# W1 and W2 of a leaf side by side in one table, brought to the slot by one copy on Pool

## The chip, the cores and the metric

The kernel runs on one core of one Trainium2 chip. The metric is the device time of one execution in microseconds (us). The core has five engines that run side by side, each with its own queue of instructions: TensorE (PE, with its weight loads PEld), VectorE (DVE), ScalarE (ACT), Pool (GpSimd) and SyncE (SP), which here only issues DMAs. They wait for each other through semaphores.

## The reference

```
x = x + cross_attention(layernorm(x), ctx)       # 8 batches, 512 rows, 256 columns, 16 heads
x = x + fff_attention(layernorm(x))
```

The second line is the part that matters here. For each of three branches q, k and v:

```
for _ in range(4):                                # a tree of 15 nodes, 16 leaves
    score = <row, node_w[cur]> + node_b[cur]
    cur = 2 * cur + 1 + (score >= 0)
leaf = cur - 15
hidden = relu(row @ w1[leaf] + b1[leaf])          # 256 -> 64
out = hidden @ w2[leaf] + b2[leaf]                # 64 -> 256
```

and then one softmax attention of 512 by 512 per batch over the q, k and v so found. Each of the 4096 rows goes to one leaf of 16 per branch.

## The kernel before

There are three stages. The attention stage takes the 8 batches in turn, and beside them ranks the rows of earlier batches by leaf and scatters them into a sorted buffer in HBM (`sorted_in`), so that each slot of 128 rows holds rows of one leaf only. A branch has 47 slots, so there are 141 in all. The leaf stage multiplies each slot by its leaf's weights. The final stage gathers the rows back and computes the softmax attention.

The leaf stage takes the slots in 71 pairs (the last has one slot), slot `a` = 0 or 1 of pair `p`. For each pair:

- SyncE loads the 256 sorted rows into `y_in` (L1379, 8 pairs deep) and stores the result `o_out` of an earlier pair (L1386).
- TensorE turns the rows (L1500), runs the first layer with `w1s` (L1510), and for the pair before it the second layer with `w2s` (L1519) and the bias (L1523). Its order in one step is: turn pair p, second layer of p - 2, first layer of p - 1. The first layer waits for `weights_set`, which says that Pool has brought the weights of the pair.
- ScalarE copies the turned rows out of PSUM (L1436) and applies Relu (L1444), once a pair. VectorE copies the result out (L1470).
- Pool brings the weights. For each slot it loads the leaf's number from `leaf_of` into a register (L1414, TENSOR_LOAD, with two register instructions behind it). Then it computes an address and copies 128 columns of W1 from `work` into `w1s` (L1417), and computes another and copies 256 columns of W2 from `w2q`, `w2k` or `w2v` into `w2s` (L1419). The slot buffers are four pairs deep (DEEP), so before pair p Pool waits for the second layer of pair p - 4 (`l2_full`). After the second slot's last copy it signals `weights_set`.

Pool also issues indirect DMAs between pairs: the last batch's scatters for k and v behind pairs 4, 7, 10, 13, 17, 21, 25 and 29 (L346), and the first gathers of the final stage behind pairs 38, 40, 42, 44, 59, 62, 65 and 68 (L358).

W1 of all three branches lies in `work`, a buffer that the attention stage uses as well, and is loaded at that stage's end (L464, 3 MB). W2 of q is loaded earlier in the last batch into a buffer of its own, `w2q` (2 MB). W2 of k and v are loaded at the start of the leaf stage, ahead of the rows of the first pair (L331, 2 MB each). The order on each queue is the order of the code.

Of the kernel before, what the change touches and what calls it, by code (L numbers as in the profile page):

```python
# [16 lines left out]
P = 128  # L17
B, N, D = 8, 512, 256
# [14 lines left out]
SORTED = ALL_SLOTS * P  # L33
LR = 32
BW = D + LEAF_W
W1, W2 = LEAVES * KC * LEAF_W, LEAVES * D
NR = 16
DEEP, LOADS, YT, HID, OUTS = 4, 8, 3, 3, 6
HALF = P // 2
# [200 lines left out]
    return 16 * sum(leaves_of(p) for p in range(n, last, OUTS))  # L240


def program(nc, x, ctx, wq, wkv, wout, bout, c_ident, c_mask, c_leaf, c_path, c_part, c_node, c_gate, c_bias, w1_tables,
            w2_tables, out):
    keep = ExitStack()
    with keep:
        def sem(name):
# [12 lines left out]
        st, mv = sb("st", [P, T, 6]), sb("mv", [P, T, 2])  # L260
        ve, rstd = sb("ve", [P, T]), sb("rstd", [P, T])
        place, leaf_place = sb("place", [P, BR, TILES], U32), sb("leaf_place", [P, BR, TILES], U32)
        w2q = sb("w2q", [P, LEAVES, D])
        work = sb("work", [P, 6656])
        y1 = sb("y1", [P, T, D])
        biases = sb("biases", [P, BR, BW], BF16)
# [9 lines left out]
        w1_loaded, bias_loaded, bias_split = sem("w1_loaded"), sem("bias_loaded"), sem("bias_split")  # L276
# [5 lines left out]
        w2q_loaded = sem("w2q_loaded")  # L282
# [110 lines left out]
        def attention_stage(es):  # L393
            def sb1(name, shape, dt=F32):
# [50 lines left out]
            carrier_p = sb1("carrier_p", [P, UNITS])  # L445
            bias_raw, bias_rem = rest[:, 0:BR * BW], flat(ctx_in[:, :, :])[:, 0:BR * BW]
            bias_p = [part.bitcast(BF16)[:, 0:BR * BW] for part in
                      (work[:, BR * W1:BR * W1 + N], rest[:, N:2 * N], rest[:, 0:N])]
# [13 lines left out]
            def sync(sp):  # L462
# [94 lines left out]
                max_rows(at, 1)  # L557
                sp.wait_ge(parts_done, 3 * B)
                load(bias_raw, c_bias, bias_loaded)
                load(flat(w2q[:, :, :]), w2_tables[0], w2q_loaded)  # L560
                for g in range(2, G):
                    max_rows(at, g)
                for g in range(G):
                    sp.wait_ge(stacked[g], 16 * STACK * B)
                load(work[:, 0:BR * W1], w1_tables, w1_loaded)
                store(at)
                sp.wait_ge(x1_stored, 16 * B)

# [754 lines left out]
        def leaf_stage(es):  # L1323
# [3 lines left out]
            def sem2(name):  # L1327
                return keep.enter_context(nc.semaphore(name))

            w2 = [w2q, sb2("w2k", [P, LEAVES, D]), sb2("w2v", [P, LEAVES, D])]  # L1330
            y_in = sb2("y_in", [P, LOADS, 2, D])
            chosen = sb2("chosen", [P, BR, NR * BR], BF16)
            b1 = sb2("b1", [P, (ALL_SLOTS + 1) // 2])
            leaf_of = sb2("leaf_of", [1, BR, NR * BR], I32)
            w1s = sb2("w1s", [P, DEEP, 2, KC, LEAF_W])
            w2s = sb2("w2s", [P, DEEP, 2, D])
            yT = sb2("yT", [P, YT, 2, KC, P])
            h = sb2("h", [P, HID, P])
# [3 lines left out]
            w2k_loaded, w2v_loaded = sem2("w2k_loaded"), sem2("w2v_loaded")  # L1342
# [28 lines left out]
            def sync(sp):  # L1371
                def load_pair(p):
                    if p in (0, SLOTS // 2, SLOTS):
                        r = p // (SLOTS // 2)
                        sp.wait_ge(scattered[r], 16 * T * B)
                    if p >= LOADS:
                        sp.wait_ge(t_full, p - LOADS + 1)
                    n = len(members(p))
                    sp.dma_start(y_in[:, p % LOADS, 0:n, :], pair_rows(sorted_in, p)).then_inc(in_loaded[p % LOADS], 16)  # L1379

                def store_pair(p):
                    sp.wait_ge(o_done, p + 1)
                    n = len(members(p))
                    if leaves_of(p) == 1:
                        r, s = divmod(2 * p, SLOTS)
                        sp.dma_start(sorted_out[r][P * s:P * (s + n), :].rearrange("(a p) d -> p a d", p=P),  # L1386
                                     o_out[:, p % OUTS, 0:n, :]).then_inc(out_stored[p % OUTS], 16)
                    else:
                        for a in members(p):
                            r, s = divmod(2 * p + a, SLOTS)  # L1390
                            sp.dma_start(sorted_out[r][P * s:P * (s + 1), :],
                                         o_out[:, p % OUTS, a, :]).then_inc(out_stored[p % OUTS], 16)

                load_table(sp, flat(w2[1][:, :, :]), w2_tables[1], w2k_loaded)
                load_table(sp, flat(w2[2][:, :, :]), w2_tables[2], w2v_loaded)
                for p in range(LOADS):
                    load_pair(p)
                for p in range(LOADS, PAIRS2 + LOADS + 4):
                    if p < PAIRS2:
                        load_pair(p)  # L1400
                    if 0 <= p - LOADS - 4:
                        store_pair(p - LOADS - 4)
            def gpsimd(pool):
                pool.wait_ge(leaf_set, 1)
                pool.wait_ge(w1_loaded, 16)
                pool.wait_ge(w2q_loaded, 16)
                for p in range(PAIRS2):
                    for a in members(p):
                        r, s = divmod(2 * p + a, SLOTS)
                        if s == 0 and r == 1:  # L1410
                            pool.wait_ge(w2k_loaded, 16)
                        if s == 0 and r == 2:
                            pool.wait_ge(w2v_loaded, 16)
                        leaf = pool.value_load(leaf_of[0:1, r, s:s + 1], min_val=0, max_val=LEAVES - 1)  # L1414
                        if p >= DEEP and a == 0:
                            pool.wait_ge(l2_full, p - DEEP + 1)
                        pool.tensor_copy(w1s[:, p % DEEP, a, :, :].rearrange("p k h -> p (k h)"),  # L1417
                                         work[:, W1 * r:W1 * (r + 1)][:, bass.ds(leaf * (KC * LEAF_W), KC * LEAF_W)])
                        last = pool.tensor_copy(w2s[:, p % DEEP, a, :], flat(w2[r][:, :, :])[:, bass.ds(leaf * D, D)])  # L1419
                    last.then_inc(weights_set, 1)  # L1420
                    if p in SCATTER_AT:
                        scatter_rows(pool, B, SCATTER_AT.index(p) + T)
                    if p in GATHER_AT:
                        r, t = divmod(GATHER_AT.index(p), T)
                        if t == 0:
# [49 lines left out]
            def tensor(pe):  # L1475
# [27 lines left out]
                def first_layer(p):  # L1503
                    pe.wait_ge(t_done, p + 1)
                    pe.wait_ge(weights_set, p + 1)
                    if p >= 2:
                        pe.wait_ge(h_done, p - 1)
                    for k in range(KC):
                        for a in members(p):
                            mm = pe.matmul(h_bank(p)[half(a), :], w1s[:, p % DEEP, a, k, :], yT[:, p % YT, a, k, :],  # L1510
                                           start=(k == 0), stop=(k == KC - 1))
                    mm.then_inc(l1_full, 1)

                def second_layer(p):
# [1 line left out]
                    if p >= 2:  # L1516
                        pe.wait_ge(o_done, p - 1)
                    for a in members(p):
                        pe.matmul(o_banks(p)[:, a, :], h[half(a), p % HID, :], w2s[half(a), p % DEEP, a, :], start=True,  # L1519
                                  stop=False)  # L1520
                    for a in members(p):
                        r, s = divmod(2 * p + a, SLOTS)
# [327 lines left out]
def tables(np, weights):  # L1850

    node, gate = np.zeros((P, KC, NR * BR), np.float32), np.zeros((NR * BR, 1), np.float32)
    w1, w2 = np.zeros((P, BR, W1), np.float32), np.zeros((BR, P, W2), np.float32)
    bias = np.zeros((P, BR, BW), np.float32)
    for r, name in enumerate("qkv"):
        of = [np.asarray(weights[f"L0_ffn_{name}_{n}"]) for n in _FFN]
        node[:, :, NR * r:NR * r + NODES] = of[0].reshape(NODES, KC, P).transpose(2, 1, 0)
        gate[NR * r:NR * r + NODES, 0] = of[1]
        w1[:, r, :] = of[2].reshape(LEAVES, KC, P, LEAF_W).transpose(2, 0, 1, 3).reshape(P, W1)
        for half in (0, P // 2):  # L1860
            w2[r, half:half + LEAF_W, :] = of[4].transpose(1, 0, 2).reshape(LEAF_W, W2)
            for k in range(PARTS):
                bias[half + NR * k:half + NR * (k + 1), r, :] = np.concatenate([of[5], of[3]], axis=1)
    return {"c_node": node, "c_gate": gate, "c_bias": bias.reshape(P, BR * BW), "c_w1": w1.reshape(P, BR * W1), "c_w2": w2}
# [4 lines left out]
_TABLES = ["c_ident", "c_mask", "c_leaf", "c_path", "c_part", "c_node", "c_gate", "c_bias", "c_w1", "c_w2"]  # L1869


def by_column(w):
# [26 lines left out]
```

## Time and profile before

| | |
|---|---|
| median of 3 timed runs | 1322.09 us (1317.07 to 1323.55) |
| profiled execution, its own time | 1317.82 us |
| span of the profiled execution | 1316.0 us |
| mean granted TensorE clock | 0.974 |
| TensorE busy | 1198.8 us (91%) |
| VectorE busy | 867.7 us (66%) |
| ScalarE busy | 706.4 us (54%) |
| Pool busy | 530.2 us (40%) |
| copies of W1 on Pool (L1417) | 141, 41.4 us, 294 ns each |

The span runs from the first to the last instruction; the execution's own time has 1.8 us around it. Busy time counts work on an engine's data path. Register instructions, branches, semaphores and the issuing of DMAs aren't counted as busy. In some views they appear under POOLq or SPq, the queue of the engine. "Issue" as a releaser means that the profile shows nothing that the engine waited for.

### The profile page before, as it was taken

Reading aid. Unit: us, or ns where it says so; the run is one execution under the profiler, and the core shown is the slowest. Engines: PE = TensorE matmul, PEld = TensorE weight load, DVE = VectorE, ACT = ScalarE, POOL = GpSimd, SP = SyncE. Lnnn points to the kernel's source line nnn. Section 1 sums busy time; section 2 is a strip of 40 time slices with the busy share of each in tenths; the row PEclk is TensorE's granted clock in tenths of the full one; section 3 lists DMA queues with packets and bytes.
Section 4 is the critical chain, followed back from the end, with each engine's and each line's share of the span. In section 5 each row is a group of like instructions: output and inputs, shape, how many; then the busy total and the mean of one; then the engine's idle time right before and its main releaser. Section 6 shows DMA issues by size and latency. Waiting matters only on the chain.

```text
span 1316.0 us, 22986 instructions
## 1 busy us (share of the span) xinstructions
PE 1198.8 (91%) x8301; PEld 632.4 (48%) x8301; DVE 867.7 (66%) x1379; ACT 706.4 (54%) x1490; POOL 530.2 (40%) x864
## 2 busy tenths in 40 slices
PE   6698998899899999989999998899988998988998
PEld 5234354335435333543543354335324565657887
DVE  4776767687687777767787777687734233336676
ACT  3055756565565656556655656565661344434553
POOL 2412202334145142424424242334351766677770
PEclk9589999999999999999999999999998999999999
DMA  3860643726064333515442551625033898964552
GB/s 111 106 176 13 97 116 106 120 38 183 15 85 105 117 53 57 149 49 73 96 138 35 75 149 50 109 37 156 41 145 148 259 283 256 271 201 122 171 176 79
DMA packets 125361, 156.78 MB, mean 119 GB/s; under 512 B 13665, under 2 KB 105921, under 8 KB 124737
## 3 DMA queue, kind: packets, MB, share of 16 engines
q1 hardware_dynamic: 115216, 129.08, 39.9%
q0 software_dynamic: 9216, 25.18, 6.9%
q8 instruction: 67, 1.10, 0.4%
q10 hardware_dynamic: 816, 1.05, 0.2%
q14 instruction: 46, 0.37, 0.1%
HBM read 59.31 MB, written 57.93 MB: 89 GB/s over the span
## 4 chain that ended last, share of the span: by engine, by line
PE 62%; DVE 18%; ACT 5%; issue 5%; POOL 5%; DMA 3%; SPq 2%; POOLq 0%; DVEq 0%; ACTq 0%
PE ps_o L1141 11%; PE ps_a L1123 9%; DVE rowmax L829 9%; PE ps_d L320 7%; PE ps_d L1101 7%; POOL rows L358 4%; PE ps_d L1103 4%; PE ps L1519 3%; PE ps L1510 3%; PE ps L1500 3%; PE ps_a L320 3%; PE ps L320 3%; SPq L464 2%; DVE rest L863 2%; PE ps_d L327 2%
## 5 line engine op out<-in xcount | busy, mean ns | idle before, releaser
L829 DVE TENSOR_REDUCE rowmax<-ps_d 128x1 f32<-128x640 f32 (+3 forms) x512 | 506.4, 1019 | 102.0 <-PE ps_d L1104 95.7
L709 ACT ACTIVATE shared<-ps_a 128x512 f32<-128x512 f32 (+1 forms) x1020 | 457.7, 521 | 213.9 <-PE ps_a L1123 208.3
L1123 PE MATMUL ps_a<-qs,ks 98*128 98x512 bf16 (+1 forms) x1020 | 278.0, 345 | 7.4 <-ACT shared L709 7.0
L1101 PE MATMUL ps_d<-ks,qs 96*128 96x512 bf16 x512 | 203.9, 398 | 46.5 <-DVE rowmax L829 24.5
L1141 PE MATMUL ps_o<-shared,v_sb 128*17 128x512 f32 (+3 forms) x2048 | 232.9, 524 | 8.9 <-ACT pv_sb L765 4.7
L1123 PEld LDWEIGHTS ps_a<-qs,ks 98*128 98x128 bf16 x1020 | 78.4, 98 | 211.7 <-ACT shared L709 134.0
L1103 PE MATMUL ps_d<-ks,qs 96*128 96x128 bf16 (+3 forms) x512 | 158.1, 309 | 0.0
L643 POOL TENSOR_TENSOR carrier_p<-half 128x1 f32<-128x1 f32 x128 | 25.1, 196 | 322.0 <-ACT shared L709 322.0
L1470 DVE COPY o_out<-ps 128x512 f32<-128x512 f32 (+1 forms) x71 | 48.9, 688 | 107.5 <-PE ps L1523 107.5
L1104 PE MATMUL ps_d<-maskb,identb 128*128 128x128 bf16 x512 | 115.8, 226 | 0.0
L652 POOL TENSOR_TENSOR work<-rest,work 128x1024 bf16<-128x1024 f32 x24 | 51.1, 2130 | 158.6 <-DVE work L865 158.6
L346 POOL DMA_INDIRECT sorted_in<-y,place x96 | 95.0, 990 | 43.5 <-issue 26.5
L1101 PEld LDWEIGHTS ps_d<-ks,qs 96*128 96x128 bf16 x512 | 50.2, 98 | 118.3 <-DVE rowmax L829 71.5
L1104 PEld LDWEIGHTS ps_d<-maskb,identb 128*128 128x128 bf16 x512 | 51.1, 100 | 66.6 <-issue 9.1
L646 POOL TENSOR_SCALAR_AFFINE_SELECT shared<-shared 128x512 f32<-128x512 f32 x128 | 82.1, 642 | 0.0
L863 DVE TENSOR_TENSOR rest<-ps_d,work 128x1024 f32<-128x1024 f32 x24 | 29.4, 1225 | 77.6 <-ACT work L694 47.1
L694 ACT ACTIVATE work<-ps_d 128x1024 bf16<-128x1024 f32 x24 | 24.6, 1023 | 90.4 <-PE ps_d L320 90.4
L1103 PEld LDWEIGHTS ps_d<-ks,qs 96*128 96x128 bf16 x512 | 51.5, 101 | 28.1 <-issue 0.8
L1141 PEld LDWEIGHTS ps_o<-shared,v_sb 128*17 128x17 f32 x2048 | 35.7, 95 | 51.1 <-issue 26.8
L1436 ACT ACTIVATE yT<-ps 128x512 f32<-128x512 f32 (+1 forms) x71 | 42.1, 594 | 33.8 <-PE ps L1500 33.8
L1444 ACT ACTIVATE h<-ps,b 128x128 f32<-128x128 f32 (+1 forms) x71 | 26.1, 367 | 62.8 <-PE ps L1510 62.8
L1417 POOL COPY w1s<-work 128x128 f32 x141 | 41.4, 294 | 41.1 <-issue 23.0
(175 smaller groups left out, 1731.5 us busy)
## 6 DMA issues: line engine op xcount, KB each, us to landing
ks<-work SPq DMA_DIRECT2D x192, 128.0 KB, 4.7
y_in<-sorted_in SPq DMA_DIRECT2D x70, 256.0 KB, 4.1
qs<-work SPq DMA_DIRECT2D x192, 64.0 KB, 4.4
sorted_in<-zeros SPq DMA_DIRECT2D x18, 512.0 KB, 4.1
sorted_in<-zeros SPq DMA_DIRECT2D x12, 640.0 KB, 6.5
sorted_out_q<-o_out SPq DMA_DIRECT2D x23, 256.0 KB, 4.3
sorted_out_k<-o_out SPq DMA_DIRECT2D x23, 256.0 KB, 4.6
sorted_out_v<-o_out SPq DMA_DIRECT2D x23, 256.0 KB, 3.8
```

What stands on the lines that cost most here:

```text
L320: mm = pe.matmul(dst, w, m, start=first and n == 0, stop=last and n == len(passes) - 1)
L346: pool.indirect_dma_start(sorted_in, bass.IndirectOffsetOnAxis(ap=place[:, r, at:at + 1], axis=0), y1[:, t, :], None).then_inc(scattered[r ...
L358: pool.indirect_dma_start(rows[:, b % 2, r, t, :], None, sorted_out[r], bass.IndirectOffsetOnAxis(ap=leaf_place[:, r, n:n + 1], axis=0)).t ...
L646: pool.affine_select(tile, tile, [[0, HG], [1, P]], ALU.is_ge, 0.0, base=0, channel_multiplier=-1).then_inc(masked, 1)
L709: act.activation(probs[:, u % 3, h, c:N], a_slot(own, ("e", u, h))[:, c:N], ACT.Exp, scale=SCALE1).then_inc(a_done, 1)
L829: dve.tensor_reduce(rowmax[:, h // HG, t, h % HG:h % HG + 1], s[:, 0:N + P * (t + 1)], AX.X, ALU.max, negate=True).then_inc(d_done, 1)
L863: dve.tensor_tensor(rest[:, :], s, parts[:, 0, n, :], ALU.subtract).then_inc(d_done, 1)
L1101: pe.matmul(s[:, 0:N], q, ks[0:SK, h, 0:N], start=True, stop=True)
L1103: pe.matmul(s[:, N:c + P], q, ks[0:SK, h, N:c + P], start=True, stop=False)
L1104: pe.matmul(s[:, c:c + P], identb[:, :], maskb[:, :], start=False, stop=True).then_inc(d_full, 1)
L1123: pe.matmul(s[:, c:N], ks[0:SK + 2, HG * g + h, tiles(jt)], qs[0:SK + 2, HG * g + h, c:N], start=True, stop=True).then_inc(a_full, 1)
L1141: mm = pe.matmul(ps_o[32 * h:32 * h + VW, c:N], v_sb[:, jt, HG * g + h, :], probs[:, u % 3, h, c:N], start=(jt == 0), stop=(jt == JT - 1))
```

## The change

W1 and W2 of a leaf are put side by side in one table: 128 columns of W1, then 256 of W2 (LW = 384). There is one such table a branch, 16 x 384 = 6144 columns, 3 MB. Pool brings the whole of a leaf with one copy of 384 columns into `ws`, and TensorE reads its two operands as slices of that. q's table lies in `work` and is loaded where W1 of all branches was; those of k and v lie in buffers of the leaf stage and are loaded where `w2k` and `w2v` were. The load and the buffer of `w2q` go. The bytes loaded are the same in all, 9 MB.

```
-W1, W2 = LEAVES * KC * LEAF_W, LEAVES * D
+LW = KC * LEAF_W + D
+LEAF_T = LEAVES * LW
...
                 load(bias_raw, c_bias, bias_loaded)
-                load(flat(w2q[:, :, :]), w2_tables[0], w2q_loaded)
...
-                load(work[:, 0:BR * W1], w1_tables, w1_loaded)
+                load(work[:, 0:LEAF_T], w_tables[0], leaf_q_loaded)
...
-            w2 = [w2q, sb2("w2k", [P, LEAVES, D]), sb2("w2v", [P, LEAVES, D])]
+            table = [work[:, 0:LEAF_T], sb2("leaf_k", [P, LEAF_T])[:, :], sb2("leaf_v", [P, LEAF_T])[:, :]]
...
-            w1s = sb2("w1s", [P, DEEP, 2, KC, LEAF_W])
-            w2s = sb2("w2s", [P, DEEP, 2, D])
+            ws = sb2("ws", [P, DEEP, 2, LW])
...
-                load_table(sp, flat(w2[1][:, :, :]), w2_tables[1], w2k_loaded)
-                load_table(sp, flat(w2[2][:, :, :]), w2_tables[2], w2v_loaded)
+                load_table(sp, table[1], w_tables[1], leaf_k_loaded)
+                load_table(sp, table[2], w_tables[2], leaf_v_loaded)
...
-                        pool.tensor_copy(w1s[:, p % DEEP, a, :, :].rearrange("p k h -> p (k h)"),
-                                         work[:, W1 * r:W1 * (r + 1)][:, bass.ds(leaf * (KC * LEAF_W), KC * LEAF_W)])
-                        last = pool.tensor_copy(w2s[:, p % DEEP, a, :], flat(w2[r][:, :, :])[:, bass.ds(leaf * D, D)])
+                        last = pool.tensor_copy(ws[:, p % DEEP, a, :], table[r][:, bass.ds(leaf * LW, LW)])
...
-                            mm = pe.matmul(h_bank(p)[half(a), :], w1s[:, p % DEEP, a, k, :], yT[:, p % YT, a, k, :],
+                            mm = pe.matmul(h_bank(p)[half(a), :], ws[:, p % DEEP, a, LEAF_W * k:LEAF_W * (k + 1)], yT[:, p % YT, a, k, :],
...
-                        pe.matmul(o_banks(p)[:, a, :], h[half(a), p % HID, :], w2s[half(a), p % DEEP, a, :], start=True,
+                        pe.matmul(o_banks(p)[:, a, :], h[half(a), p % HID, :], ws[half(a), p % DEEP, a, KC * LEAF_W:LW], start=True,
                                   stop=False)
```

On Pool, at the start of the leaf stage (slots 0 and 1), the queue holds this before; an ISA row is one or more register instructions, and a wait in brackets is for the row's semaphores:

```order
L1414 TENSOR_LOAD leaf_of [waits w2q_loaded,w1_loaded,leaf_set]
L1414 ISA x2
L1417 ISA
L1417 COPY w1s<-work 128x128
L1419 ISA
L1419 COPY w2s<-w2q 128x256
L1414 TENSOR_LOAD leaf_of
L1414 ISA x2
L1417 ISA
L1417 COPY w1s<-work 128x128
L1419 ISA
L1419 COPY w2s<-w2q 128x256
```

And this with the change, for the same two slots:

```order
L1410 TENSOR_LOAD leaf_of [waits leaf_q_loaded,leaf_set]
L1410 ISA x2
L1413 ISA
L1413 COPY ws<-work 128x384
L1410 TENSOR_LOAD leaf_of
L1410 ISA x2
L1413 ISA
L1413 COPY ws<-work 128x384
```

One address instruction and one copy a slot are gone, and the loads of the leaf's number stand closer together.

On SyncE, from the last batch to the first rows of the leaf stage, the queue before:

```order
L464 DMA rest<-in_c_bias_dram 128x960 [waits parts_done]
L464 DMA w2q<-in_c_w_dram 128x4096
L464 DMA qs<-mrow 1x4x512 [waits a_done]
L464 DMA qs<-mrow 1x4x512
L464 DMA qs<-mrow 1x4x512 [waits a_done]
L464 DMA qs<-mrow 1x4x512
L464 DMA work<-in_c_w_dram 128x6144 [waits stacked2,stacked3,stacked1,stacked0]
L464 DMA x_dram<-x1s 128x4x256 [waits d_done]
L331 DMA w2k<-in_c_w_dram 128x4096 [waits x1_stored]
L331 DMA w2v<-in_c_w_dram 128x4096
L1379 DMA y_in<-sorted_in 128x2x256 [waits scatteredq]
```

And with the change:

```order
L463 DMA rest<-in_c_bias_dram 128x960 [waits parts_done]
L463 DMA qs<-mrow 1x4x512 [waits a_done]
L463 DMA qs<-mrow 1x4x512
L463 DMA qs<-mrow 1x4x512 [waits a_done]
L463 DMA qs<-mrow 1x4x512
L463 DMA work<-in_c_leaves_dram 128x6144 [waits stacked2,stacked3,stacked1,stacked0]
L463 DMA x_dram<-x1s 128x4x256 [waits d_done]
L330 DMA leaf_k<-in_c_leaves_dram 128x6144 [waits x1_stored]
L330 DMA leaf_v<-in_c_leaves_dram 128x6144
L1376 DMA y_in<-sorted_in 128x2x256 [waits scatteredq]
```

The load of `w2q` is gone, and the two loads ahead of the first rows have 6144 columns instead of 4096.

## Rows read from the trace of the kernel before

**Rows 1.** Busy time by stretch: engines, granted clock, DMA share, GB/s.

```profile
1030.00:1050.00 20.00, 20.00 (x189) 12.86 (x187) 6.92 (x10) 10.12 (x21) 15.22 (x43) 1.00 0.96 298
1090.00:1110.00 20.00, 17.68 (x162) 11.30 (x162) 6.11 (x10) 8.68 (x18) 12.52 (x37) 1.00 0.86 249
```

**Rows 2.** Timeline of ScalarE: start, us, instruction, idle before (pairs 1, 14, 24, 26, 69).

```profile
1031.69 0.37 ACT L1444 ACTIVATE h<-ps,b 128x128 f32<-128x128 f32 x1 [0.74 <-PE ps L1510]
...
1056.62 0.37 ACT L1444 ACTIVATE h<-ps,b 128x128 f32<-128x128 f32 x1 [0.74 <-PE ps L1510]
...
1075.80 0.37 ACT L1444 ACTIVATE h<-ps,b 128x128 f32<-128x128 f32 x1 [0.74 <-PE ps L1510]
...
1080.36 0.37 ACT L1444 ACTIVATE h<-ps,b 128x128 f32<-128x128 f32 x1 [1.20 <-PE ps L1510]
...
1171.62 0.37 ACT L1444 ACTIVATE h<-ps,b 128x128 f32<-128x128 f32 x1 [1.37 <-PE ps L1510]
```

**Rows 3.** Waits of TensorE, 1028 to 1175: total us, times, longest.

```profile
PE ps L1510 <- issue: 7.5, 21, 1.2
```

**Rows 4.** Timeline of TensorE, first layer of pair 26.

```profile
1079.67 0.66 PE L1510 MATMUL ps<-yT,w1s 128*64 128x128 f32 x8 [0.39 <-issue]
```

**Rows 5.** Timeline of Pool, copies of pairs 14, 24, 26 and 69.

```profile
1051.40 0.30 POOL L1417 COPY w1s<-work 128x128 f32 x1
...
1052.79 0.40 POOL L1419 COPY w2s<-w2q 128x256 f32 x1
...
1073.51 0.29 POOL L1417 COPY w1s<-work 128x128 f32 x1 [0.76 <-PE ps L1523]
1073.74 0.40 POOL L1419 COPY w2s<-w2k 128x256 f32 x1
...
1079.16 0.40 POOL L1419 COPY w2s<-w2k 128x256 f32 x1
...
1169.62 0.30 POOL L1417 COPY w1s<-work 128x128 f32 x1
```

**Rows 6.** Single lines of Pool: ns least/median/most, first and last start.

```profile
L1414 POOLq TENSOR_LOAD <-leaf_of x141: 282/322/958, 1018.9 to 1170.3; - x141
L1417 POOL COPY w1s<-work x141: 283/293/305, 1022.5 to 1171.0; 128x128 f32 x141
L1419 POOL COPY w2s<-w2k x47: 390/400/401, 1072.3 to 1121.8; 128x256 f32 x47
```

**Rows 7.** Chain of waits, 1018 to 1022: start, us, what (one slot in Pool's queue).

```profile
1020.09 0.05 POOLq L1419
...
1020.21 0.29 POOLq L1414
...
1021.01 0.29 POOLq L1414
```

**Rows 8.** Timeline of Pool, first copies of pairs 38 and 41.

```profile
1103.12 0.29 POOL L1417 COPY w1s<-work 128x128 f32 x1 [0.69 <-PE ps L1523]
...
1111.20 0.30 POOL L1417 COPY w1s<-work 128x128 f32 x1
```

**Rows 9.** DMA issues: KB each, us from issue to landing.

```profile
work<-in_c_w_dram SPq DMA_DIRECT2D x1, 3072.0 KB, 10.5
w2q<-in_c_w_dram SPq DMA_DIRECT2D x1, 2048.0 KB, 9.4
...
w2v<-in_c_w_dram SPq DMA_DIRECT2D x1, 2048.0 KB, 12.7
```

**Rows 10.** Timeline of SyncE's queue: start, us, DMAs issued.

```profile
963.74 0.34 SPq L464 DMA_DIRECT2D work<-in_c_w_dram  x1
...
1002.91 0.43 SPq L331 DMA_DIRECT2D w2v<-in_c_w_dram  x1
...
1023.97 5.05 SPq L1379 DMA_DIRECT2D y_in<-sorted_in  x10
```

**Rows 11.** Timeline of Pool, first gather of the final stage behind the last store.

```profile
1178.68 0.94 POOL L358 DMA_INDIRECT rows<-sorted_out_v,leaf_place  x1 [2.16 <-DMA sorted_out_v<-o_out]
```

More of the change, by code:

```diff
@@ L240, in stored, with program @@
     return 16 * sum(leaves_of(p) for p in range(n, last, OUTS))
-def program(nc, x, ctx, wq, wkv, wout, bout, c_ident, c_mask, c_leaf, c_path, c_part, c_node, c_gate, c_bias, w1_tables,
-            w2_tables, out):
+def program(nc, x, ctx, wq, wkv, wout, bout, c_ident, c_mask, c_leaf, c_path, c_part, c_node, c_gate, c_bias, w_tables,
+            out):
     keep = ExitStack()
@@ L262, in program @@
         place, leaf_place = sb("place", [P, BR, TILES], U32), sb("leaf_place", [P, BR, TILES], U32)
-        w2q = sb("w2q", [P, LEAVES, D])
         work = sb("work", [P, 6656])
@@ L275, in program @@
         route_loaded, route_set, node_loaded = sem("route_loaded"), sem("route_set"), sem("node_loaded")
-        w1_loaded, bias_loaded, bias_split = sem("w1_loaded"), sem("bias_loaded"), sem("bias_split")
+        leaf_q_loaded, bias_loaded, bias_split = sem("leaf_q_loaded"), sem("bias_loaded"), sem("bias_split")
         page_set, shifted, p_links = sem("page_set"), sem("shifted"), sem("p_links")
@@ L281, in program @@
         scattered = [sem(f"scattered{r}") for r in "qkv"]
-        w2q_loaded = sem("w2q_loaded")
         pool_setup, dve_setup, cleared = sem("pool_setup"), sem("dve_setup"), sem("cleared")
@@ L447, in attention_stage @@
             bias_p = [part.bitcast(BF16)[:, 0:BR * BW] for part in
-                      (work[:, BR * W1:BR * W1 + N], rest[:, N:2 * N], rest[:, 0:N])]
+                      (work[:, LEAF_T:LEAF_T + N], rest[:, N:2 * N], rest[:, 0:N])]
             raw_q, raw_kv, raw_out = shared[:, 0:512], shared[:, 512:1536], shared[:, 1536:2048]
@@ L1340, in leaf_stage @@
             ps = es.enter_context(nc.psum_tensor("ps", [P, 8, 512], F32))
-            w2k_loaded, w2v_loaded = sem2("w2k_loaded"), sem2("w2v_loaded")
+            leaf_k_loaded, leaf_v_loaded = sem2("leaf_k_loaded"), sem2("leaf_v_loaded")
             leaf_full, spread_full, chosen_set = sem2("leaf_full"), sem2("spread_full"), sem2("chosen_set")
@@ L1404, in gpsimd @@
                 pool.wait_ge(leaf_set, 1)
-                pool.wait_ge(w1_loaded, 16)
-                pool.wait_ge(w2q_loaded, 16)
+                pool.wait_ge(leaf_q_loaded, 16)
                 for p in range(PAIRS2):
@@ L1410, in gpsimd @@
                         if s == 0 and r == 1:
-                            pool.wait_ge(w2k_loaded, 16)
+                            pool.wait_ge(leaf_k_loaded, 16)
                         if s == 0 and r == 2:
-                            pool.wait_ge(w2v_loaded, 16)
+                            pool.wait_ge(leaf_v_loaded, 16)
                         leaf = pool.value_load(leaf_of[0:1, r, s:s + 1], min_val=0, max_val=LEAVES - 1)
@@ L1852, in tables @@
     node, gate = np.zeros((P, KC, NR * BR), np.float32), np.zeros((NR * BR, 1), np.float32)
-    w1, w2 = np.zeros((P, BR, W1), np.float32), np.zeros((BR, P, W2), np.float32)
+    table = np.zeros((BR, P, LEAVES, LW), np.float32)
     bias = np.zeros((P, BR, BW), np.float32)
@@ L1858, in tables @@
         gate[NR * r:NR * r + NODES, 0] = of[1]
-        w1[:, r, :] = of[2].reshape(LEAVES, KC, P, LEAF_W).transpose(2, 0, 1, 3).reshape(P, W1)
+        table[r, :, :, 0:KC * LEAF_W] = of[2].reshape(LEAVES, KC, P, LEAF_W).transpose(2, 0, 1, 3).reshape(P, LEAVES, -1)
         for half in (0, P // 2):
-            w2[r, half:half + LEAF_W, :] = of[4].transpose(1, 0, 2).reshape(LEAF_W, W2)
+            table[r, half:half + LEAF_W, :, KC * LEAF_W:] = of[4].transpose(1, 0, 2)
             for k in range(PARTS):
                 bias[half + NR * k:half + NR * (k + 1), r, :] = np.concatenate([of[5], of[3]], axis=1)
-    return {"c_node": node, "c_gate": gate, "c_bias": bias.reshape(P, BR * BW), "c_w1": w1.reshape(P, BR * W1), "c_w2": w2}
+    return {"c_node": node, "c_gate": gate, "c_bias": bias.reshape(P, BR * BW),
+            "c_leaves": table.reshape(BR, P, LEAF_T)}
 _FFN = ["node_w", "node_b", "w1", "b1", "w2", "b2"]
 _INS = ["x", "ctx_1024", "L0_xattn_Wq", "L0_xattn_Wkv", "L0_xattn_Wout", "L0_xattn_bout"]
-_TABLES = ["c_ident", "c_mask", "c_leaf", "c_path", "c_part", "c_node", "c_gate", "c_bias", "c_w1", "c_w2"]
+_TABLES = ["c_ident", "c_mask", "c_leaf", "c_path", "c_part", "c_node", "c_gate", "c_bias", "c_leaves"]
 def by_column(w):
```

## The prediction

> **What bounds the kernel now.** I read the busy times by stretch first, then the pitch of the pairs, then TensorE's waits, then TensorE and Pool side by side in time, and last the small steps of Pool's queue.
>
> The change touches the leaf stage alone, about 1028 to 1175 us: 71 pairs of slots. From 1030 to 1050 TensorE is busy 20.00 of 20.00 us; from 1090 to 1110 it is 17.68, and the granted clock is 1.00 in both [rows 1]. So the limit changes half way, and the clock isn't why. ScalarE's Relu, one a pair, shows the pitch: from pair 1 (1031.69) to pair 24 (1075.80) it is 44.11 / 23 = 1.918 us, with TensorE always busy. From pair 24 to pair 69 (1171.62) it is 95.82 us for 45 pairs, where 45 x 1.918 = 86.3. So 9.5 us are lost there [rows 2], and that is the most that this stage can give back while its matmuls stay the same.
>
> TensorE's listed waits there are almost all in front of the first layer (L1510), 7.5 us in 21 pieces, with "issue" as releaser [rows 3]; gaps too short to be listed are the rest of the 9.5. "Issue" names nobody, so the clock times must: Pool's last copy of a pair ends at 1079.16 + 0.40 = 1079.56, and the first layer starts at 1079.67, a tenth of a microsecond behind [rows 4, 5]. TensorE waits for `weights_set`, which Pool signals.
>
> Pool is late because it is slow, not because it is held. Its first copies of pairs 14, 24 and 69 start at 1051.40, 1073.51 and 1169.62: 2.21 us a pair, then 2.136 a pair [rows 5], both above 1.918. At pair 14 it still leads: its copies end at 1052.79 + 0.40 = 1053.19, while that pair's Relu starts at 1056.62. Pair 26 shows how far a Relu is behind its first layer: 1080.36 against 1079.67, 0.7 us. So pair 14's first layer starts at 1055.9, and Pool's lead there is 2.7 us [rows 2, 4, 5]. By pair 24 it is gone.
>
> What makes a Pool pair long? Its copies take 0.29 and 0.40 us, and the second starts 0.23 behind the first, so a slot is 0.63 us of engine work [rows 5, 6]; two slots are 1.26, far below 2.136. The queue is the limit. The chain shows one slot in small steps: the leaf number's load begins at 1020.21 and the next slot's at 1021.01, so 0.80 us a slot when the load is short (0.29) [rows 7]. And the load is not always short: 0.282 at least, 0.322 in the median, 0.958 at most [rows 6]. A pair is 2 x 0.80 plus what its loads take beyond 0.29, plus the indirect DMAs that Pool issues among the pairs.
>
> **The change, part by part.** One copy a slot goes, with its address step: in the chain that is the step of L1419 at 1020.09 and the issue behind it, until the next load begins at 1020.21, so 0.12 us of queue time a slot, 0.24 a pair [rows 7]. The copy that stays has 384 columns. From 128 to 256 columns the duration grows by 0.107, so I estimate about 0.51 us [rows 6]; the queue needs 0.80 - 0.12 = 0.68 a slot, so the longer copy stays beneath it. If that cover were gone (behind an indirect DMA the queue runs ahead), the engine's own slot is 0.63 before and an estimated 0.51 after: the same 0.12 again.
>
> The sum: Pool's pair goes from 2.136 to 1.896, below 1.918. Between pairs 14 and 24 it goes from 2.21 to 1.97, so the lead of 2.7 shrinks by only 0.5. The worst burst of gathers is from pair 38 (1103.12) to 41 (1111.20), 8.08 us for three pairs [rows 8]; less 0.72 that is 7.36 against 5.75 of TensorE, 1.6 us, within the lead of about 2 that is left. So the waits go: 9.5, of which I leave 0.2 to single late loads.
>
> Bounds on the 0.24: below, the long loads may end when something else lets them, and give back what was saved before them; then only short loads gain, 0.12 a pair. Pool's pair is then 2.016, 0.098 above 1.918: 4.4 us over 45 pairs, less some 1.0 of lead left at pair 24, so 3.4 lost and 6.1 gained. Above, anything over 0.24 gains no more than the 9.5. That a load grows is a rival below.
>
> The tables. w1 for all branches (3 MB) and w2 of q (2 MB) were two loads; now q's table (3 MB) takes the later place, and Pool, which wants it at 1020, finds it landed at 963.7 + 10.5, as before [rows 9, 10]. The early 2 MB load goes, with 0.4 us of SyncE's queue while it waits for maxima anyway: nothing. But the two loads at the start of the stage are 3 MB each, not 2. The second was issued at 1002.9, right behind the first, and landed 12.7 us later, at 1015.6: 4.19 MB in about 13 us. So 2.1 MB more are 6.6 us, until 1022.2 [rows 9, 10]. The first pair's rows are asked for at 1023.97, behind the scatters, so the cover is 1.8 us. The four scatters that q's rows wait for now share the DMA engines with the tail of the tables. I take 0.3 us. Bounds: nothing at the rate just used; at that of w2q's load (2.1 MB in 9.4 us) 6.3 MB take 28.2 us, until 1031, which puts the first rows some 5 us late [rows 9].
>
> TensorE's matmuls and their order don't change; its operand is another slice of the same size. Behind the stage all moves as one: Pool's gathers of v start at 1178.68, on the landing of the last pair's store, after 2.16 us of idle time [rows 11]. Pool has that much room, and it ends its own part no later against TensorE than now, so the gain goes through in full.
>
> So: 9.5 - 0.2 - 0.3 = 9.0 us. The profiled execution took 1317.82 (span 1316.0) and would take 1308.8. It lies 4.3 below the median of the three timed runs, 1322.09, to which the prediction is put: 1313.1.
>
> **Rivals.**
>
> *The load grows.* For it: the loads were long about every second time and nothing here says what lengthens them. With one copy fewer they start earlier against the other engines. If a load took 0.60 in the mean, a slot would be 0.68 - 0.29 + 0.60 = 0.99, a pair 1.98, and with about 0.1 for the indirect DMAs 2.08: 45 x 0.056 = 2.5 gained, 1319.6. Against: the median is 0.322. The Trainium skill has such a rule (DMA: Bandwidth & Descriptors, "Latency and other measured facts"): a floor of about 600 ns for a register load from memory. The trace does not agree with it as a floor here, 0.282 being the shortest of 141; by the rule the gain would be this rival's, by the row the forecast's.
>
> *The tables come late.* At w2q's rate the stage starts 5 us later and gives back 9.3: 4.3 gained, 1317.8. Against it: the w1 load, 3.1 MB in 10.5 us, was faster than that [rows 9].
>
> *Pool isn't the limit.* If the tenth of a microsecond were chance and something else let TensorE go, nothing would move: 1322. The match at 21 waits makes it unlikely.
>
> *Slower: the load follows directly on a copy's issue.* Now a load starts 0.12 after the first copy was issued; afterwards at once, at each of 141 slots. Were it held up by the copy before it, which now lasts 0.51, it would take about 0.75: a slot 1.14, a pair 2.28 + 0.1 = 2.38, and 45 x (2.38 - 2.136) = 11 us more, 1333. It decides from the point where the mean load grows by 0.12, which eats the saving. Against: short loads occur while copies run (the one at 1020.21).
>
> **How the numbers follow.** Forecast 0.64, its own range 1307 to 1317 with the timed runs' spread of 6 us. The load grows 0.15, the tables late 0.07, Pool not the limit 0.06, slower 0.08. A gain of 0.5% (about what a measurement can tell) is 6.6 us; the forecast passes it but for its low end and the noise, which leaves 0.57 faster. Same is 0.34: the first three rivals and the forecast's tail. Slower 0.09. The range 1307.5 to 1321 takes in the first two rivals.
>
> **What would show it.** The waits "issue" before the first layer gone or under 1 us; Relu's pitch 1.918 to the end; Pool's waits for the second layer of four pairs before returning, beyond pair 14; one Pool copy a slot of about 0.5 us; the slot in the chain at about 0.68; first rows asked for at about 1024. I am wrong if Pool's pair stays above 2 us, if the loads' median rises above 0.45, or if the first transposes start over 1 us later.

## The result and the profile after

| | before | with the change |
|---|---|---|
| median of the timed runs | 1320.89 us (6 runs, 1317.07 to 1323.55) | 1309.28 us (6 runs, 1307.77 to 1312.67) |
| ratio | | 0.9916, 95% interval 0.9894 to 0.9937 |
| span of the profiled execution | 1316.0 us | 1307.4 us |

So the change is faster by about 11 us (8 to 14). The forecast was a gain of 9.0 us, and a time of 1313.1 us.

The answer to [rows 1] is TensorE's busy time by stretch. Columns: stretch, us, busy time and count of PE, PEld, DVE, ACT and POOL, granted clock, DMA share, GB/s.

```profile
1030.00:1050.00 20.00, 19.75 (x187) 12.87 (x185) 6.22 (x9) 10.61 (x22) 11.53 (x21) 1.00 0.97 301
1090.00:1110.00 20.00, 20.00 (x192) 12.85 (x191) 7.18 (x11) 10.08 (x21) 12.93 (x23) 1.00 0.94 279
```

From 1090 to 1110 TensorE was busy 17.68 us before and is 20.00 now. (The 0.25 us missing in the first stretch are at its start: the stage begins later here, see below.) Relu gives the pitch, as in [rows 2]; ScalarE's timeline with the change, pairs 1, 24 and 69:

```profile
1033.62 0.37 ACT L1438 ACTIVATE h<-ps,b 128x128 f32<-128x128 f32 x1 [0.74 <-PE ps L1504]
...
1077.73 0.37 ACT L1438 ACTIVATE h<-ps,b 128x128 f32<-128x128 f32 x1 [0.74 <-PE ps L1504]
...
1163.98 0.37 ACT L1438 ACTIVATE h<-ps,b 128x128 f32<-128x128 f32 x1 [1.13 <-PE ps L1504]
```

Pairs 1 to 24 take 44.11 us, to the hundredth what they took before. Pairs 24 to 69 take 86.25 instead of 95.82: the pitch is 1.917 to the end. In TensorE's waits from 1028 to 1175 the 7.5 us of [rows 3] have no successor. All that the list still has (total, times, longest):

```profile
PE ps L319 <- DVE qkT L372: 1.4, 1, 1.4
PE ps L1513 <- ACT h L1438: 0.9, 2, 0.5
PE ps L1720 <- DVE o_out L1464: 0.7, 1, 0.7
PE ps L1720 <- DVE qkT L372: 0.6, 1, 0.6
PE ps L1504 <- ACT yT L1430: 0.3, 1, 0.3
```

The first layer (L1504) waits 0.3 us in all, once, for ScalarE. Pool's own lines, beside [rows 6] (ns least/median/most, first and last start):

```profile
L1410 POOLq TENSOR_LOAD <-leaf_of x141: 282/308/1250, 1021.0 to 1159.0; - x141
L1413 POOL COPY ws<-leaf_k x47: 498/509/519, 1071.8 to 1116.3; 128x384 f32 x47
```

The copy takes 0.509 us; 0.51 was the estimate. The loads have not become shorter: the most is even 1.25 us. Pool's timeline shows the slot:

```profile
1079.92 0.51 POOL L1413 COPY ws<-leaf_k 128x384 f32 x1 [0.19 <-issue]
1080.59 0.51 POOL L1413 COPY ws<-leaf_k 128x384 f32 x1 [0.16 <-issue]
1081.27 0.51 POOL L1413 COPY ws<-leaf_k 128x384 f32 x1 [0.17 <-issue]
```

1080.59 - 1079.92 = 0.67 us a slot, where [rows 7] had 0.80. The engine still idles 0.16 us before each of these copies, so it is still the queue that sets the slot. The first copies of pairs 24 and 69 start at 1072.49 and 1158.32, 1.907 us a pair instead of 2.136 [rows 5]. Its lead at pair 24 is about 2.9 us (copies end at about 1074.2, the first layer starts 0.7 before the Relu of 1077.73), where it had nothing left before.

One list misleads here. In Pool's waits from 1028 to 1175 the second layer is named 23 times for 18.4 us, as if TensorE held Pool. One of these waits, at pair 4, is real and long (4.8 us). Most of the later ones are not holds. Take pair 62:

```profile
1144.83 0.51 POOL L1413 COPY ws<-leaf_v 128x384 f32 x1 [0.87 <-PE ps L1517]
```

The second layer that this copy had to wait for had signalled 0.60 us before the copy started. The address step in the queue, which holds the wait, starts 0.05 us behind the step ahead of it, as in a slot that waits for nobody; what kept the engine idle was the load of the leaf's number. Where Pool is truly held, as in half of the pairs of the kernel with small stores below, that gap is some 0.35 us. By this sign TensorE holds Pool in pairs 4 to 6 and, beyond them, in pairs 59 (0.4 us) and 68 (0.1 us). So Pool runs at its own pace, 1.90 us a pair from pair 24 to 69, and that is only just under TensorE's 1.917.

The ends of the stage answer to [rows 9], [rows 10] and [rows 11]. The tables and the first rows on SyncE's queue (start, us, what), then the landing time of the last table (KB, us):

```profile
1005.05 0.43 SPq L330 DMA_DIRECT2D leaf_v<-in_c_leaves_dram  x1
1026.14 5.17 SPq L1376 DMA_DIRECT2D y_in<-sorted_in  x10
```

```profile
leaf_v<-in_c_leaves_dram SPq DMA_DIRECT2D x1, 3072.0 KB, 17.3
```

The last table lands at 1022.4, 3.8 us before the first rows are asked for. At the other end, the first gather behind the last store:

```profile
1170.17 0.94 POOL L357 DMA_INDIRECT rows<-sorted_out_v,leaf_place  x1 [5.05 <-DMA sorted_out_v<-o_out]
```

Before, it was 1178.68 with 2.16 us idle. Pool now idles 5.05 us there, because it is done earlier against TensorE.

The spans differ by 8.6 us, and the parts add up so. The last store of x1 is issued at 1001.74 instead of 999.59: 2.15 us later, in a stage that the change doesn't touch but for one DMA fewer. From there to the first Relu it takes 29.96 instead of 29.68: 0.28 more. From the first Relu to the last 134.13 instead of 144.20: 10.07 less. From the last Relu to the end 141.57 instead of 142.53: 0.96 less. Only the 10.07 can be put down to the change. The ten profiles without an addition to the attention stage issue the last store of x1 between 997.8 and 1005.8, and the part behind the last Relu takes 140.2 to 145.0 us in the nine whose final stage is this one, so the 2.15 and the 0.96 are within what varies from one execution to the next.

### The profile page after: what moved, and what is told of

Read it like the earlier page. It is cut to its first block, busy times and chain, and to the rows that moved or that the text cites. A ratio compares the mean times of both kernels' runs of the same rounds, so it can differ in the third digit from the quotient of the medians.

```text
span 1307.4 us, 22703 instructions
## 1 busy us (share of the span) xinstructions
PE 1198.6 (92%) x8301; PEld 630.1 (48%) x8301; DVE 867.4 (66%) x1379; ACT 706.7 (54%) x1490; POOL 513.9 (39%) x723
## 4 chain that ended last, share of the span: by engine, by line
PE 64%; DVE 18%; ACT 5%; issue 4%; POOL 4%; SPq 2%; DMA 2%; DVEq 0%; POOLq 0%; ACTq 0%
PE ps_o L1139 11%; PE ps_a L1121 9%; DVE rowmax L827 9%; PE ps_d L1099 7%; PE ps_d L319 7%; PE ps_d L1101 4%; PE ps L1513 3%; PE ps L319 3%; PE ps L1504 3%; PE ps L1494 3%; POOL rows L357 3%; PE ps_a L319 3%; SPq L463 2%; DVE rest L861 2%; PE ps_d L326 2%
## 5 line engine op out<-in xcount | busy, mean ns | idle before, releaser
L319 PE MATMUL ps<-v,p2T 128*128 128x256 f32 x384 | 55.0, 294 | 2.9 <-DVE res L1690 2.7
```

Source lines behind the costliest of these rows:

```text
L319: mm = pe.matmul(dst, w, m, start=first and n == 0, stop=last and n == len(passes) - 1)
```

## The experiments

All ratios are to the kernel before, timed beside it on the same chip. "Relu 0 to 70" is the time from the first pair's Relu to the last's in the profile. TensorE's floor for it is 70 x 1.917 = 134.1 us.

**Two copies out of the joint table.** From the changed kernel:

```
-                        last = pool.tensor_copy(ws[:, p % DEEP, a, :], table[r][:, bass.ds(leaf * LW, LW)])
+                        pool.tensor_copy(ws[:, p % DEEP, a, 0:KC * LEAF_W], table[r][:, bass.ds(leaf * LW, KC * LEAF_W)])
+                        last = pool.tensor_copy(ws[:, p % DEEP, a, KC * LEAF_W:LW],
+                                                table[r][:, bass.ds(leaf * LW + KC * LEAF_W, D)])
```

> The joint tables and their loads stay; a slot gets two copies again, 128 columns and 256, both out of the joint table. Theory (Pool's queue sets the pair): a slot in the queue takes 0.80 us again instead of 0.67, the waits before the first layer come back, 9 to 10 us are lost, so a ratio of about 1.000 to the kernel before (0.998 to 1.003, the larger tables costing 0.3 us). Rival (the tables or their loads brought the gain): it keeps the gain, ratio 0.992. What this kernel has over the kernel before is the price of the tables alone.

Measured: 0.9999 (0.9981 to 1.0016), 1322.67 us. The whole gain is gone. Pool's timeline shows both sides of it, two slots 0.80 us apart:

```profile
1084.44 0.29 POOL L1413 COPY ws<-leaf_k 128x128 f32 x1 [0.28 <-PE ps L1519]
1084.68 0.40 POOL L1414 COPY ws<-leaf_k 128x256 f32 x1
1085.24 0.29 POOL L1413 COPY ws<-leaf_k 128x128 f32 x1 [0.16 <-issue]
```

TensorE's waits in the stage begin with this line:

```profile
PE ps L1506 <- issue: 9.5, 21, 0.8
```

So the joint table, its buffers and its loads bring and cost nothing that can be measured (within 0.2%). The gain is the second copy's.

**A copy of one column.** The same split, but at column 1:

```
-                        last = pool.tensor_copy(ws[:, p % DEEP, a, :], table[r][:, bass.ds(leaf * LW, LW)])
+                        pool.tensor_copy(ws[:, p % DEEP, a, 0:1], table[r][:, bass.ds(leaf * LW, 1)])
+                        last = pool.tensor_copy(ws[:, p % DEEP, a, 1:LW], table[r][:, bass.ds(leaf * LW + 1, LW - 1)])
```

> The changed kernel with the 384 columns of a slot split into a copy of 1 column and one of 383. The engine does hardly more work, the queue has one address instruction and one copy more. Theory (queue): the slot is 0.80 us as with the 128 and 256 split, 9 us are lost, ratio to the kernel before 0.998 to 1.003. Rival (the columns or the engine's time for a copy set the pair): the loss is a quarter or less of that, ratio 0.992 to 0.994.

Measured: 1.0001 (0.9982 to 1.002), 1321.97 us. One column in a copy of its own costs as much as 128. Pool's timeline:

```profile
1059.16 0.19 POOL L1413 COPY ws<-work 128x1 f32 x1 [0.18 <-issue]
1059.28 0.51 POOL L1414 COPY ws<-work 128x383 f32 x1
1059.95 0.19 POOL L1413 COPY ws<-work 128x1 f32 x1 [0.16 <-issue]
```

The tiny copy starts only 0.12 us before the next one, yet the slot is 0.79 us again. What counts is that there is a second instruction.

**Copies of 512 columns.** From the changed kernel, for k and v, with WIDE = 128:

```
-                        last = pool.tensor_copy(ws[:, p % DEEP, a, :], table[r][:, bass.ds(leaf * LW, LW)])
+                        wide = LW + WIDE if r else LW
+                        last = pool.tensor_copy(ws[:, p % DEEP, a, 0:wide], table[r][:, bass.ds(leaf * LW, wide)])
```

> The changed kernel with copies of 512 columns for k and v (128 more than needed, 94 of 141 slots), so about 0.62 us of engine time instead of 0.51 with the same number of instructions in the queue. Theory (the queue sets the slot at 0.67 us): the slot stays 0.67 us when its load is short, no waits before the first layer, ratio to the kernel before 0.991 to 0.993, as with the change. Rival (the engine's time sets it): slots of k and v 0.78 us, a pair 0.2 us longer, waits come back in k and v, ratio 0.995 or more.

Measured: 0.99 (0.9882 to 0.9919), 1307.3 us, as fast as the change and just below the range of the theory. The copies are longer, by Pool's line:

```profile
L1415 POOL COPY ws<-leaf_k x47: 606/615/619, 1068.1 to 1113.7; 128x512 f32 x47
```

but Relu 0 to 70 is 134.13 us, the same as with 384 columns. A third more columns cost no time, and one more copy with its address step costs the whole gain: together these two settle that the queue was the limit and not the engine. The limit of this test is that 0.615 us still fits beneath the queue's 0.67; what a wider copy would cost isn't shown. The lead over TensorE was also thinner here, 0.4 us at its least, in pair 45.

**Six buffers instead of four, on the kernel before.**

```
-DEEP, LOADS, YT, HID, OUTS = 4, 8, 3, 3, 6
+DEEP, LOADS, YT, HID, OUTS = 6, 8, 3, 3, 6
```

> The kernel before with slot buffers six pairs deep instead of four, nothing else. Theory (Pool is slower than TensorE at every pair, and a lead only postpones it): two pairs more of lead are 2 x 1.918 = 3.8 us, so 3.8 of the 9.5 us of waits go, ratio 0.997 (0.996 to 0.998), and the waits begin some ten to twenty pairs later. Rival (Pool is held by the buffers): all 9.5 go, ratio 0.992 to 0.993.

Measured: 0.9971 (0.9954 to 0.9989), 1317.83 us, so the time is the theory's. ScalarE's timeline shows where the waits begin, here pairs 34 and 35:

```profile
1096.35 0.37 ACT L1444 ACTIVATE h<-ps,b 128x128 f32<-128x128 f32 x1 [0.74 <-PE ps L1510]
1098.43 0.37 ACT L1444 ACTIVATE h<-ps,b 128x128 f32<-128x128 f32 x1 [0.90 <-PE ps L1510]
```

It is pair 35 instead of 25: ten pairs later, then the same slope. The profiled execution itself doesn't show the gain in full: Relu 0 to 70 is 143.36, only 0.84 us under the one of before, and its waits are 7.3 us. But that one was low: four profiles of kernels with two copies and four buffers have 145.6 in the mean (the table below), and 143.36 is 2.2 under that. The loads' length differs from execution to execution, so one profile of a queue-bound kernel isn't enough for 4 us; the ratio rests on 12 runs. That the buffers alone held Pool is ruled out by both: all of the waits would have gone.

**Small stores.** On the kernel before, the leaf stage's two stores (L1386 and L1391) take 16 columns of 256, and three DMAs in the attention stage write zeros to the result buffer, so that 240 of a row's 256 result columns are left out of the sum:

```
-                        sp.dma_start(sorted_out[r][P * s:P * (s + n), :].rearrange("(a p) d -> p a d", p=P),
-                                     o_out[:, p % OUTS, 0:n, :]).then_inc(out_stored[p % OUTS], 16)
+                        sp.dma_start(sorted_out[r][P * s:P * (s + n), 0:16].rearrange("(a p) d -> p a d", p=P),
+                                     o_out[:, p % OUTS, 0:n, 0:16]).then_inc(out_stored[p % OUTS], 16)
...
+                    if b in (2, 3, 4):
+                        load(sorted_out[b - 2].rearrange("(s p) d -> p s d", p=P),
+                             zeros[:, :].unsqueeze(1).broadcast_to([P, SLOTS, D]), cleared_out)
```

> The kernel before, but the leaf stage stores 16 of 256 columns of each result row; the rest of those rows is left out (zeros, written earlier by three extra DMAs in the attention stage). As many DMAs and packets are issued, with a sixteenth of the bytes. Theory: what lengthens the loads of the leaf number is the traffic of the stores beside that of the loads; then the long loads go (median 0.29, most near 0.3) and Pool's pair falls below 1.918 outside of the indirect DMAs, with the waits before the first layer under 3 us. Rival (the issuing of the DMAs or the packets' number does it): loads as long as before, waits 7 us or more.

**Its partner**, with the same three DMAs and the full stores:

> The partner of the kernel with small stores: the same three extra DMAs in the attention stage, but full stores. Both theories: the loads of the leaf number and the waits before the first layer as in the kernel before (loads 0.28 to 1.0 us, waits about 7 to 9 us); the whole run may be some us longer for the extra DMAs.

Measured, one run each: 1366.37 us with small stores and 1375.81 with full ones. Both are far above the kernel before because of the three DMAs: they lengthen the attention stage, whose last store of x1 is issued at 1057.89 and 1055.60 us instead of 999.59. So the two are compared with each other, in the leaf stage alone. With small stores, the load of the leaf's number (ns) and, in the second fence, the busy times of 20 us:

```profile
L1419 POOLq TENSOR_LOAD <-leaf_of x141: 282/288/720, 1077.2 to 1214.9; - x141
```

```profile
1160.00:1180.00 20.00, 20.00 (x191) 13.01 (x190) 7.57 (x11) 9.92 (x21) 15.93 (x45) 1.00 0.68 165
```

With full stores, the same two:

```profile
L1419 POOLq TENSOR_LOAD <-leaf_of x141: 281/325/1090, 1074.9 to 1228.2; - x141
```

```profile
1160.00:1180.00 20.00, 17.02 (x156) 10.81 (x156) 5.56 (x9) 8.55 (x18) 14.73 (x38) 1.00 0.91 254
```

Of the 141 loads, 5 are over 0.35 us with small stores and 69 with full ones; the means are 0.295 and 0.465 us. Relu 0 to 70 is 134.13 against 145.71 us, and the lead of Pool never falls below 3 us with small stores. The number of DMAs and of packets (143456 in the whole run) is the same, so it is the bytes: with the DMA engines at 0.85 over the whole leaf stage the load is slow half of the time, at 0.62 hardly ever. The old two-copy queue would have kept pace with TensorE but for that. How the bytes lengthen a load isn't shown.

**Gathers of k ahead of the last store.** The 5.05 us of idle time suggested it. From the changed kernel, at the start of Pool's final stage:

```
-                for t in range(T):
-                    gather_rows(pool, 1, 0, t)
+                for r in range(2):
+                    for t in range(T):
+                        gather_rows(pool, 1, r, t)
                 rows_stored(pool, BR - 1)
...
-                    for r in range(1 if b == 1 else 0, BR):
+                    for r in range(2 if b == 1 else 0, BR):
```

> The changed kernel with the four gathers of k for batch 1 put ahead of Pool's wait for the last store of v, which is idle time of 5.05 us in the trace. Theory (the first half of the final stage waits for Pool's gathers, 1.25 us each): the 4 x 1.25 us leave the chain, v's gathers start 0 to 0.3 us later, TensorE's wait of 4.8 us for k's rows goes; 4 to 5 us faster than the changed kernel, ratio to the kernel before 0.988. Rival (TensorE bounds the final stage): the waits move to a later batch or don't matter, under 1 us, ratio 0.991 to 0.992.

Measured: 0.9876 (0.9854 to 0.9898), 1304.94 us. Pool's timeline, the first gather of k and the first of v:

```profile
1170.17 0.95 POOL L357 DMA_INDIRECT rows<-sorted_out_k,leaf_place  x1 [0.30 <-issue]
...
1175.17 0.94 POOL L357 DMA_INDIRECT rows<-sorted_out_v,leaf_place  x1 [0.30 <-issue]
```

TensorE's waits in the final stage, first with the change alone, then with the early gathers:

```profile
PE ps L1720 <- DMA rows<-sorted_out_k,leaf_place: 4.8, 1, 4.8
...
PE ps L1720 <- DMA rows<-sorted_out_q,leaf_place: 1.5, 3, 0.6
```

```profile
PE ps L1721 <- DMA rows<-sorted_out_q,leaf_place: 2.1, 1, 2.1
...
PE ps L319 <- DVE v L372: 1.3, 1, 1.3
```

The wait of 4.8 us is gone, and some 2 us of it come back as a longer wait for q and one for v. The expectation had v's gathers start at most 0.3 us later; against the last Relu they start 5.49 us behind it instead of 4.34, so 1.15 later. The two kernels were then timed together:

> The changed kernel itself, timed beside the one with early gathers on the same chip. Expected: ratio to the kernel before 0.990 to 0.992.

> The kernel with k's gathers for batch 1 ahead of the wait for v's last store, again, on the same chip as the change. Theory (Pool's gathers bound the first half of the final stage): 3.5 to 5 us below the changed kernel, ratio to the kernel before 0.987 to 0.988. Rival (no gain of its own): the same time as the changed kernel within 1.5 us.

Measured: the change 0.9872 (0.9854 to 0.9889), 1307.87 us; with early gathers 0.9851 (0.9827 to 0.9875), 1304.91 us. They are 3.0 us apart: less than I expected, more than the rival. The runs of each (1306.56 to 1308.31 and 1301.99 to 1307.28) overlap, so that it is faster is likely and its size is uncertain. The profiles agree: from the last Relu to the end it takes 138.0 and 138.4 us with early gathers, and 141.6 and 140.2 with the change alone. My expectation of the change itself, 0.990 to 0.992, was missed; more on that below.

**Gathers of q inside the leaf stage.** From the kernel with early gathers:

```
+NEXT_AT = (48, 51, 54, 57)
...
+                    if p in NEXT_AT:
+                        gather_rows(pool, 1, 0, NEXT_AT.index(p))
```

> The kernel with early gathers of k, and the four gathers of q for batch 1 moved from the end of the leaf stage to behind pairs 48, 51, 54 and 57, into Pool's new lead of 2.8 to 4.2 us. Theory: each costs Pool some 0.5 us net there, within the lead, so Relu's pitch stays at 1.918; v's gathers start up to 5 us earlier than with the early gathers alone, so its waits of 2.1 us for q's rows and 1.3 us for v go: ratio 0.985 to 0.987, up to 3 us below the 0.9876 of the early gathers alone. Rival (the lead is used up and the waits come back in the leaf stage, or the final stage is bound by TensorE by then): ratio 0.988 to 0.990.

Measured: 0.9889 (0.9875 to 0.9904), 1306.06 us, the rival's range. The lead was spent as expected and nearly enough: the first layer's waits in the stage are now

```profile
PE ps L1507 <- issue: 0.4, 1, 0.4
```

and the Relu of pairs 60 and 63 comes 2.12 and 2.39 us behind its predecessor, 0.7 us lost. The final stage waits 1.4 us for q's rows instead of 2.1, and 1.4 for v instead of 1.3. The gathers of v did not start up to 5 us earlier: they start 5.17 us behind the last Relu instead of 5.49, because Pool then sits idle for 2.93 us until the last store of v has landed. From the last Relu to the end it takes 137.6 us, at most 0.8 less than with the early gathers alone, about what the leaf stage lost. So gathers brought forward still further buy nothing more.

## Why the prediction was right, and where its sizes were off

*Pool's queue sets the pair, TensorE waits for it.* Shown, by three kernels: the same columns with one of them in a separate copy take the gain back in full, 128 more columns in the same copy take none, and the joint table with its copy split in two gives the time of before. All 21 listed waits of the kernel before also end 0.10 us behind the end of a Pool copy, not only the one of pair 26. And Pool was slow and not held: by the gap ahead of its address step the second layer held it in pair 4 alone. One reading was off: gaps too short to be listed come to some 0.4 us, not to the rest of the 9.5. The rest is that a wait costs the pair about 0.07 us more than the gap that is listed (pair 26: a gap of 0.39, and its Relu 0.46 late).

*0.12 us of queue time a slot.* Right: 0.67 instead of 0.80. It was read from one slot of the chain before the first pair, and it held for the loaded stage, since the loads' extra time adds to it and doesn't hide it. That can be seen in the queue's own steps. Taken from the end of one load of a leaf's number to the start of the next, so without the load itself, the queue needs (medians, us):

| kernel | first slot of a pair | second slot |
|---|---|---|
| before | 0.53 | 0.52 |
| two copies, joint table | 0.52 | 0.50 |
| copy of one column | 0.52 | 0.50 |
| the change | 0.40 | 0.38 |
| 512 columns | 0.40 | 0.38 |

For the second slots behind which no gather or scatter is issued, the median is the same behind loads under and over 0.35 us: 0.52 behind both before (38 and 16 slots), 0.38 behind both with the change (32 and 22). So the saving is 0.12 to 0.13 us, and a long load is paid in full on top. A gather or scatter adds about 0.45 us. From pair 24 to 69 the loads take 42.4 us before and 43.6 with the change, and all the rest of the queue 53.8 and 42.0: the gain is in the rest. The engine's own slot was put at 0.63 and 0.51; behind an indirect DMA, where copies run without a gap, they start 0.57 and 0.45 apart, the same 0.12 less.

The lower bound, that long loads would end at a fixed time and give the saving back, did not come true. Their mean is 0.454 us before and 0.476 with the change (all 141, one by one), so they took back 0.02 of 0.13 a slot.

*9.5 us of waits, of which 0.2 remain.* The waits were gone altogether. The lead never fell below about 2 us in this profile (4.3 at pair 38, 2.2 at pair 45, behind the gathers), but in the two profiles with early gathers, whose leaf stage is the same, it was down to 1.4 and 1.0. One sign that was named did not come: Pool was to wait for the second layer of four pairs before beyond pair 14, and but for pairs 59 and 68 it didn't. It was hardly fast enough for that: its pair took 1.90 us, where 1.896 was the forecast and TensorE takes 1.917. To the 9.5 came 0.5 at the first pair, whose Relu was followed by the second 2.42 us later before and 1.92 with the change; that is 10.07 in the stage. This is a wait of TensorE for the second pair's rows. With the change alone it is absent, but in the repeated run of the change the same pair takes 2.02 and in the repeated run with early gathers 2.26, though nothing before it differs. So it varies from execution to execution, and the change can't be credited with it.

*The tables cost 0.3 us.* The part from the store of x1 to the first Relu is 0.28 longer in the profile, and the two-copy kernel, which has these tables, is level with the kernel before (0.9999). The size can't be told from nothing. The tables landed 17.3 us after their issue, where I had reckoned 19.3. (The bound's 5 us of lateness doesn't follow from its own numbers: tables landing at 1031 against rows asked for at 1023.97 would be 7.)

*It goes through to the end.* Right: the gather behind the last store came 8.5 us earlier, and from the last Relu to the end nothing was lost that stands out of the 140 to 145 us which that part takes in other executions.

*The sum, 9.0.* The measured 11 (and 16.6, in the medians of the second timing) are more. This is the term that was mis-sized: the 9.5 us come from one profiled execution, and that one was among the fastest of its kernel, 1317.82 us. The waits differ from execution to execution with the loads. Relu 0 to 70 in the profiles of kernels with two copies and four buffers, and of kernels with one copy:

| two copies | Relu 0 to 70 | one copy | Relu 0 to 70 |
|---|---|---|---|
| before | 144.20 | the change | 134.13 |
| two copies, joint table | 146.53 | the change, again | 134.22 |
| copy of one column | 145.95 | 512 columns | 134.13 |
| full stores, with the zeros | 145.71 | early gathers | 134.13 |

The left column spreads over 2.3 us, the right one stands at TensorE's floor. (The repeated kernel with early gathers took 134.47, 0.34 of it in that first pair.) The mean of the left is 145.6, so 11.5 us of gain in the mean instead of 10.07. I put the prediction to the median by adding the 4.3 us between the profiled execution and the median to both kernels. Part of them belonged to the waits, and should have been added to the gain. That gives some 11.5 us; the rest of the 16.6 isn't explained by any of these profiles. In that timing the kernel before ran at 1324.51, against 1320.3 to 1321.8 in the others, and the changed one did not follow it. Its granted clock was lower there, 0.967 to 0.970 over its seven runs, where the changed kernel beside it had 0.970 to 0.973 and the kernel before had 0.971 and 0.972 in the mean in the other two timings of the experiments. Among its 29 runs on another chip the longer ones also have the lower clock, so the clock goes with a part of the difference; why it was lower stays open.

*The rivals.* A load that grows to 0.60 in the mean: no, 0.476. The rule of the Trainium skill (DMA: Bandwidth & Descriptors, "Latency and other measured facts"), about 600 ns as a floor, is not borne out: 0.282 us was the shortest of the 141 loads here. Tables that come late: no. Pool not the limit: no. The load held up directly behind a copy: no, in the slots of 0.67 us it starts with the copy and lasts under 0.3 us.

## What to carry to other kernels

An engine that is 40% busy can be the limit: look at how far behind it the waiting engine starts (a tenth of a microsecond, 21 times), and at the steps of its queue, not at its busy time. When a queue is the limit, join instructions, even if the joined one does more work; columns were free there and instructions weren't. A list of waits can name an engine that had long been done: check it against the steps of the queue. And where a limit depends on a latency that varies, take its price from several executions.

## What the runs showed of the hardware

- A register load from the on-chip memory on Pool takes 0.28 us at the least, and up to 1.6 us in the worst of 141 (the repeated kernel with early gathers) while the DMA engines are 0.9 busy. Storing 16 of 256 columns, with as many DMAs, brought the number of long ones (over 0.35 us) from 69 to 5 of 141. Pool's queue pays every load in full: the time from a load's end to the next one's start is 0.52 us in the median before, behind short loads and behind long ones alike.
- A Pool copy of 1 column takes 0.19 us, of 128 columns 0.29, of 256 0.40, of 384 0.51 and of 512 0.615: about 0.107 us for 128 columns (float32, 128 partitions) on top of 0.19.
- In the queue, a copy and its address step cost 0.12 to 0.13 us, whether the copy has 1, 128 or 256 columns; 128 columns more in the same copy cost the queue nothing (0.38 us beside the load in both).
- An indirect DMA among the slots costs Pool's queue about 0.45 us (0.97 instead of 0.52 beside the load before, 0.84 instead of 0.38 with the change).
